# Feed-forward weight scratch: column slabs against whole rows

## What was changed

The conversion takes whole rows. A slab of gate or up is 128 full rows of the matrix (8 KB of int8 per partition), and of down 128 full rows (2 KB of int8 per partition), so down has 64 slabs of 512 KB of bf16 and the loop goes from 48 to 96 slabs; stage and waits are the same. The reads of the last phase do the regrouping: a gate or up tile is gathered from `scr_WG` or `scr_WU` in runs of 512 elements (1 KB), and a down tile from `scr_WD` in runs of 128 elements (256 B), where before each partition read one run of 16 KB.

```diff
-    scr_WD = nc.dram_tensor("scr_WD", [16, 128, 8192], BF16, kind="Internal").ap()
+    scr_WD = nc.dram_tensor("scr_WD", [64, 128, 2048], BF16, kind="Internal").ap()
...
+            NRP = 96
             def rp_src(c):
                 if c < 16:
-                    return w_gate[:, 512 * c:512 * (c + 1)].rearrange("(a p) o -> p a o", p=128)
+                    return w_gate[128 * c:128 * (c + 1), :]
                 if c < 32:
-                    return w_up[:, 512 * (c - 16):512 * (c - 15)].rearrange("(a p) o -> p a o", p=128)
-                return w_down[:, 128 * (c - 32):128 * (c - 31)].rearrange("(n p) h -> p n h", p=128)
+                    return w_up[128 * (c - 16):128 * (c - 15), :]
+                return w_down[128 * (c - 32):128 * (c - 31), :]
...
+            def rp_stage_ap(c):
+                return rp_stage[c % 2][:] if c < 32 else rp_stage[c % 2][:, 0:2048]
...
-                    for c in range(48):
+                    for c in range(NRP):
                         if c >= 1:
                             g.wait_ge(s_rpst[(c - 1) % 2], 16 * ((c - 1) // 2 + 1))
-                        nfree = 16 if c < 32 else 64
-                        g.dma_start(rp_stage[c % 2][:].rearrange("p (a o) -> p a o", a=nfree),
-                                    rp_src(c)).then_inc(s_rpld[c % 2], 16)
+                        g.dma_start(rp_stage_ap(c), rp_src(c)).then_inc(s_rpld[c % 2], 16)
...
-                        s.dma_start(rp_dst(c), rp_stage[c % 2][:]).then_inc(s_rpst[c % 2], 16)
+                        s.dma_start(rp_dst(c), rp_stage_ap(c)).then_inc(s_rpst[c % 2], 16)
...
-                        sync.dma_start(wgbuf[oc % 2], scr_WG[oc]).then_inc(b_wg2[gidx % 2], 16)
-                        sync.dma_start(wubuf[oc % 2], scr_WU[oc]).then_inc(b_wg2[gidx % 2], 16)
+                        sync.dma_start(wgbuf[oc % 2].rearrange("p (c o) -> p c o", c=16),
+                                       scr_WG[:, :, 512 * oc:512 * (oc + 1)]
+                                       .rearrange("c p o -> p c o")).then_inc(b_wg2[gidx % 2], 16)
+                        sync.dma_start(wubuf[oc % 2].rearrange("p (c o) -> p c o", c=16),
+                                       scr_WU[:, :, 512 * oc:512 * (oc + 1)]
+                                       .rearrange("c p o -> p c o")).then_inc(b_wg2[gidx % 2], 16)
...
-                        sync.dma_start(wdbuf[hc % 2], scr_WD[hc]).then_inc(b_wd2[pidx % 2], 16)
+                        sync.dma_start(wdbuf[hc % 2].rearrange("p (n h) -> p n h", n=64),
+                                       scr_WD[:, :, 128 * hc:128 * (hc + 1)]
+                                       .rearrange("n p h -> p n h")).then_inc(b_wd2[pidx % 2], 16)
```

More of the change, by code:

```diff
@@ L707, in _ @@
                     sync.wait_ge(s_p0sp, 16 * NPT)
-                    sync.wait_ge(s_rpst[0], 16 * 24)
-                    sync.wait_ge(s_rpst[1], 16 * 24)
+                    sync.wait_ge(s_rpst[0], 16 * 48)
+                    sync.wait_ge(s_rpst[1], 16 * 48)
         wqkv_scope.close()
```

## What the kernel has to compute

```python
xn = _layernorm(x, axis=-1)                       # x: 2 x 8192 x 2048
s = _L0_attn_ref(xn, w_qkv, w_proj, q_gain)       # causal attention, ternary weights
...
def _qmatmul(x, w_int8, scale):
    y = jnp.einsum('bsh,ho->bso', x, w_int8.astype(x.dtype))
    return y * scale
gate = jax.nn.silu(_qmatmul(x, w_gate, s_gate))   # w_gate, w_up: int8 2048 x 8192
up = _qmatmul(x, w_up, s_up)
fuse = gate * up
ffn = _qmatmul(fuse, w_down, s_down)              # w_down: int8 8192 x 2048
...
x = x + s * _silu(ffn)
```

## The kernel as it stood

| what | value |
|---|---|
| time, median of 2 runs | 14781.27 us (14753.81 to 14808.74) |
| the profiled execution, its own time and span | 14690.63 us, 14689.1 us |
| busy share of the span | PE 54%, DVE 40%, ACT 15%, POOL 1% |
| slabs of gate, up and down in the conversion | 16, 16 and 16, each 2048 KB of bf16 |
| median landing of a slab's load | gate 10.1 us, up 10.0 us, down 14.4 us |
| median landing of a slab's store | 6.3 us |
| POOL's issue of one load | gate, up 1.14 us, down about 2.74 us |
| a gate/up step, from one gate load to the next | 27.6 us |
| PE waiting for gate/up tiles | 62.1 us, at the first step of each block |
| 2048 KB from `scr_XnT`, in runs of 1 KB | 8.8 us to landing |

### Profiler output for the unedited kernel

The page is one execution under the profiler, slowest core; times in us unless marked ns, Lnnn a source line. Parts: engine busy times, 40 slices in busy tenths (PEclk is TensorE's granted clock), DMA queues, the critical chain, the costliest instruction groups (busy, mean ns, idle before and its releaser), DMA issues.

```text
span 14689.1 us, 128025 instructions; the slowest of 8 cores (14618.2 to 14689.1 us)
## 1 busy us (share of the span) xinstructions
PE 7871.1 (54%) x33027; PEld 3428.5 (23%) x33027; DVE 5876.4 (40%) x17260; ACT 2265.2 (15%) x6394; POOL 150.8 (1%) x142
## 2 busy tenths in 40 slices
PE   1100344444433965555785555557955555555875
PEld 1000122221111422222332222223322222222332
DVE  8600344444455101555200566562003656656100
ACT  0000111111111100222100222221001222222000
POOL 0001000000000000000000000000000000000000
PEclk9999766666655987555897555557876555555887
DMA  2589411111100332000233000002221000000332
GB/s 35 121 246 205 79 51 52 53 50 45 35 10 19 153 96 71 8 8 14 103 114 95 20 10 11 6 12 92 108 86 48 7 8 13 1 13 7 126 108 87
DMA packets 640903, 890.31 MB, mean 61 GB/s; under 512 B 427984, under 2 KB 588000, under 8 KB 597728
## 3 DMA queue, kind: packets, MB, share of 16 engines
q1 hardware_dynamic: 425568, 643.04, 13.4%
q0 software_dynamic: 207744, 138.42, 7.0%
q10 hardware_dynamic: 6912, 100.67, 1.6%
HBM read 693.32 MB, written 159.38 MB: 58 GB/s over the span
## 4 chain that ended last, share of the span: by engine, by line
PE 36%; DVE 17%; issue 7%; DMA 6%; ACT 5%; DVEq 2%; SPq 0%; ACTq 0%
PE b_tp L986 7%; PE b_pss L1064 6%; PE b_acc L1100 6%; PE b_pss L1073 6%; ACT b_P L1292 5%; PE b_acc L1003 5%; DVE b_ncm L1150 5%; DMA b_S<-scr_WpT 4%; DVE b_PT L1185 4%; DVE b_P L1169 4%; PE b_acc L1092 2%; PE b_pss L969 2%; DVE b_pss L1147 1%; DMA b_q<-scr_Q 1%; DVEq L1173 0%
## 5 line engine op out<-in xcount | busy, mean ns | idle before, releaser
L986 PE MATMUL b_tp<-idb,b_P 128*128 128x128 bf16 x8704 | 1497.7, 264 | 1734.0 <-DVEq L1174 1230.4
L1292 ACT ACTIVATE b_P<-b_pss,b_ncm 128x512 bf16<-128x512 f32 x2176 | 1480.0, 686 | 4336.6 <-DVE b_ncm L1150 4327.6
L1150 DVE TENSOR_REDUCE b_ncm<-b_pss 128x1 f32<-128x512 f32 x2176 | 1448.0, 689 | 932.6 <-PE b_pss L969 910.0
L969 PE MATMUL b_pss<-b_shC,b_q 128*128 128x512 bf16 x2176 | 1187.0, 556 | 1123.2 <-ACT b_P L1292 869.0
L1185 DVE COPY b_PT<-b_tp 128x256 bf16<-128x256 bf16 x4352 | 1219.1, 292 | 970.6 <-PE b_tp L986 922.1
L986 PEld LDWEIGHTS b_tp<-idb,b_P 128*128 128x128 bf16 x8704 | 909.2, 104 | 2406.1 <-issue 2227.0
L501 PE MATMUL a_tp<-idb,a_xn 128*128 128x128 bf16 x1024 | 176.3, 264 | 1525.3 <-ACT a_xn L475 1511.2
L1241 DVE SCALAR_TENSOR_TENSOR b_PT<-b_pss,su_col,b_gts 128x512 bf16<-128x512 f32 x256 | 192.3, 751 | 1740.2 <-PE b_pss L1076 1740.2
L1092 PE MATMUL b_acc<-b_shB,b_S 128*128 128x512 bf16 x960 | 353.4, 548 | 740.3 <-DMA b_S<-scr_WpT 740.3
L969 PEld LDWEIGHTS b_pss<-b_shC,b_q 128*128 128x128 bf16 x2176 | 224.3, 103 | 2010.8 <-issue 1993.0
L1003 PE MATMUL b_acc<-b_PT,b_shC 128*128 128x512 bf16 x2496 | 674.2, 439 | 8.5 <-DVE b_PT L1185 3.4
(11 more groups left out here) (180 smaller groups left out, 7374.4 us busy)
## 6 DMA issues: line engine op xcount, KB each, us to landing
a_x<-xb SPq DMA_DIRECT2D x64, 1024.0 KB, 5.1
b_shB<-scr_WG SPq DMA_DIRECT2D x32, 2048.0 KB, 8.0
b_shC<-scr_WU SPq DMA_DIRECT2D x32, 2048.0 KB, 12.7
b_shC<-scr_WG SPq DMA_DIRECT2D x32, 2048.0 KB, 8.0
b_S<-scr_WU SPq DMA_DIRECT2D x32, 2048.0 KB, 12.8
b_S<-scr_WD SPq DMA_DIRECT2D x32, 2048.0 KB, 8.3
b_P<-scr_WD SPq DMA_DIRECT2D x32, 2048.0 KB, 8.1
p_rp<-w_gate POOLq DMA_DIRECT2D x16, 2048.0 KB, 10.1
```

The costliest lines, as they stand in the source:

```text
L969: t_.matmul(ps_s[idx % 3][:], qsb2[:, 512 * (hidx % 2) + 128 * qs:512 * (hidx % 2) + 128 * (qs + 1)], Ksb[:, 512 * kc:512 * (kc + 1)], sta ...
L986: t_.transpose(tp_slot(idx), Pb[:, 128 * j:128 * (j + 1)], idb[:]).then_inc(b_ptp, 1)
L1150: v.reduce_max(ncm[:, par + kc:par + kc + 1], ps_s[idx % 3][:], axis=AXX, negate=True).then_inc(b_cm, 1)
L1292: s.activation(Pb[:, 512 * kc:512 * (kc + 1)], ps_s[idx % 3][:], AF.Exp, bias=ncm[:, par + kc:par + kc + 1], scale=1.0, accum_out=dens[:, ...
```

## Expected

The conversion's serial slab loop and the passes' wait for the projection tile were taken to lie on the path that sets the end. 180 + 222 + 8 = 410 us more gave 15190 us, range 15010 to 15420 us.

## On the chip

New time over old: 1.0185, so slower.

The kernel got slower: 15015.27 us (median of 11 runs, 14949.38 to 15334.0) against 14731.93 us for the kernel before (median of 10 runs), a ratio of 1.0185 (95% interval 1.0147 to 1.0222), which is +272 us (0.0185 x 14731.93). Ratios and their intervals leave out the runs in which the cores of one die ran at a lower granted clock: one of the 11 here (15334.0 us; the other ten have a median of 14987.89 us), two of the 13 of the kernel before beside the experiments (median of the others 14709.12 us), two of four with the down tile one pass ahead, and five of six with the down half alone, whose profile is therefore read on the other die.

What follows compares the result with a forecast made beforehand.

Steps and rivals of the forecast that it cites:

- the passes: Last phase: the projection tile, queued behind the down tile, comes 3.7 us later in 60 of 64 passes, 222 us.
- the first gate/up steps: First steps of gate and up, whose tiles are now gathered: they add perhaps 8 us.
- The conversion grows by about 180 us: Conversion before phase A: small down slabs add 240 us, faster large loads take 60 us off.
- the price of a small slab: Conversion of down: load 5.2, store 3.0, turnaround 1.0 us, 64 x 9.2 = 589 us against 349 us before.
- The gain on the large slabs: Conversion of gate and up: whole-row loads drop from about 10 to 8.1 us, 32 x 1.9 = 60 us off.
- the gathers stay hidden: Gate/up reads: two landings of 8.8 us fit into a step of 27.6 us, so no wait.
- The prediction's own case for less: Small slabs +100 us, large ones -96 us, gather 2.5 us a pass (+150 us): 14935 us, not slower by 2%.

## Afterwards

### Why the prediction was right about the passes and wrong about the conversion

**The main cause.** In each of the 64 passes of the last phase SyncE's queue takes a 2 MB tile of the down weights and behind it the 512 KB tile of the projection weights, which TensorE needs first. Reading the down tile in 256 B runs delays the projection tile behind it, and TensorE has nothing to do until that tile lands. Over the eight cores this wait grew from 738.6 to 1020.6 us, +282 us, while the mean span grew by 282 us; that the two agree so closely is partly chance, as the first gate/up steps took another 22 us. Two edits show it. With the regrouping of the down weights moved from these reads to the stores of the conversion, so that a down tile is again read in 16 KB runs, the wait is 759.9 us. With the slow gather kept and only moved behind the projection tile, one pass ahead, the wait is 393.4 us and the kernel takes 0.9812 of the time before. The Trainium skill, "DMA: Bandwidth & Descriptors", section "Queues, rings and completion order", says that each DMA engine consumes the descriptors of one queue in ring order; the trace agrees, as the projection tile lands in 14.2 us behind the gather and in 4.7 us ahead of it.

**Right in mechanism, short in size: the passes.** The prediction put the projection tile 3.7 us later in 60 of 64 passes, 222 us, from another 2 MB tile that was already read in 256 B runs (11.8 us against 8.1 us). The place and the mechanism held; the size was 282 us, 4.7 us in each of 60 passes. The down tile itself landed in 12.4 us, a little more than the 11.8 us that it was priced by. The prediction counted no wait of TensorE for the down tile, and there was none: TensorE's waits list none, and in the pass that was followed its matmuls with that tile waited 1.16 us, for VectorE.

**Wrong: "The conversion grows by about 180 us".** The conversion before phase A turns the int8 weights into bf16 slab by slab; the prediction added 240 us for 64 small down slabs in place of 16 large ones and took off 60 us for faster gate and up slabs. It did not grow: VectorE's wait until phase A is 892.1 us before and 892.0 us after. The step that failed is the price of a small slab, "load 5.2, store 3.0 and turnaround 1.0 us: 64 x 9.2 = 589 us". A load lands in 3.5 us, a store in 2.6 us, and one slab takes 383.3 / 62 + 0.53 = 6.7 us with POOL's issue, 430 us for 64; the 16 slabs before took 349 us, so down costs 81 us more and not 240. The load was set 0.9 us above a plain read of 512 KB (4.3 us), for no stated reason, and came out 0.8 us below it. The load casts from int8, so it reads half the bytes that it writes; that this is why it was faster than the plain read was not tested. The gain on the large slabs was undersized in the same way: their load fell from 10.1 to 7.4 us, below the 8.1 us of a plain 2 MB read by which it was priced, and POOL's issue from 1.14 to 0.53 us. With gate and up alone in whole rows the conversion shortened by 86 us, not by 60; with down alone it lengthened by 66 us on four cores. The two cancel to within 20 us.

**Small: the first gate/up steps.** Put at 8 us, they cost 22 us (57.5 to 80.0 us). Two gate tiles and two up tiles are issued together there, each now a gather; at the first block the issue of the up tile that TensorE waits for was itself held up, 3.67 us against 0.42 us before. Behind the first steps the gathers stay hidden, as forecast: TensorE waits for a gate or up tile four times, before and after, and with gate and up alone changed the time is 0.9961 of the kernel before (0.9914 to 1.0007).

**The sum.** 180 + 222 + 8 = 410 us was forecast, 15190 us with a range of 15010 to 15420; 0 + 282 + 22 = 304 us is what the waits show, and 272 us what the times show. The 15015.27 us lie at the lower edge of that range, and 14987.89 us, without the highest run, below it. The prediction's own case for less had the conversion nearly right (7 us a small slab, 3 us off each large one, together 4 us more) but put the gather at 2.5 us a pass, against the 4.7 us that it cost; so neither of its two sums had both terms right. The loss was real, and it came from where it was expected, but at 1.0185 it stays under the 2% that were given a chance of 0.72, though the interval, up to 1.0222, does not exclude them.

### What to carry to other kernels

Before regrouping data in a read, see what stands behind that read in its queue: the cost appeared here as the wait for the next tile, not for the one that got slower. Regroup where it is paid once: a down slab is stored once and read four times, and scattering in the store cost 76 us of conversion where gathering in the reads cost 282 us. What was best here is to issue the slow read a pass ahead, behind what is needed first: that took the wait to 393.4 us, below the kernel before's, with runs of 256 B as they were. The same order with runs of 16 KB was not tried.

### What the runs showed of the hardware

- A queue can hold up the issue itself: behind the down tile in 256 B runs, SyncE's issue of a 512 KB tile took 9.70 us in place of 0.36 us. The hold-up was there before the change, one place further back: behind the down tile in 16 KB runs and the projection tile, the issue of the 256 KB residual took 7.94 us, which TensorE did not wait for; after the change it took 2.20 us. Whether the same gather on another queue would delay the tile as much was not tried.
- Runs of 1 KB are not free: a gate tile landed in 10.5 us against 8.0 us in 16 KB runs, with an up tile in flight beside it. The runs of a partition also lie 2 MB apart there, and the two were not tried apart. The Trainium skill, "DMA: Bandwidth & Descriptors", section "Specifications", gives 512 B as the least transfer for line rate, by which runs of 1 KB should cost nothing; this row disagrees, and the measurement decides.
- Writing in 256 B runs was not cheaper than reading in them: a 512 KB store scattered so landed in 3.9 us against 2.6 us in 4 KB runs, which is 76 / 16 = 4.8 us of conversion for every 2 MB of down weights, and the gathering reads cost 282 / 64 = 4.4 us for every 2 MB tile. The store was the better place only because it is paid 16 times and not 64.
